# Two tiles of zn in two steps on two engines, and one tile of keys stacked earlier

## The diff under test

`zn`'s tiles 0 and 1 were one VectorE instruction each (less the mean, times `rstd`), after the statistics of all four tiles. Now VectorE subtracts their means right after the first half's variance, into a new tile `z_mid`, and ScalarE multiplies by `rstd`. VectorE takes tile 1 of `zn_T` out ahead of `zn`'s tiles 2 and 3. GpSimd's high part of the keys' first half, one instruction of 256 columns, becomes two of 128, tile 1 first; VectorE's low part is split likewise. VectorE makes the low part of tile 1 and stacks that tile ahead of the high and low parts of q's second half; the low part of tile 0 follows the stack of q. The counts of the semaphores are changed to match.

```diff
--- before.py
+++ after.py
@@ -94,6 +94,7 @@
         rstd = sb("rstd", [P, 2, NT])
 
         xn = sb("xn", [P, NT, D])
+        z_mid = sb("z_mid", [P, HTILES, D])
         zn = sb("zn", [P, NT, D])
         zn_T = sb("zn_T", [P, T])
         xn_T = sb("xn_T", [P, P + T])
@@ -168,7 +169,9 @@
         s_mv = sem("mean_var_done")
         s_var = sem("var_eps_done")
         s_rs = sem("rstd_done")
-        s_zn = sem("zn_tiles_done")
+        s_z_mid = sem("tiles_0_and_1_less_their_means_done")
+        s_zn_first = sem("zn_tiles_0_and_1_done")
+        s_zn = sem("zn_tiles_2_and_3_done")
         s_zn_ps = sem("zn_tiles_turned")
         s_zn_T_even = sem("zn_T_tiles_0_and_2_done")
         s_zn_T_odd = sem("zn_T_tiles_1_and_3_done")
@@ -322,7 +325,8 @@
             pool.wait_ge(s_q_all0, 1)
             nc.gpsimd.tensor_scalar(q_hi[:, half(0)], q_all[:, half(0)], low, 0.0, ALU.mult, ALU.add).then_inc(s_q_hi, 1)
             pool.wait_ge(s_k_all, 1)
-            nc.gpsimd.tensor_scalar(k_hi[:, half(0)], k_all[:, :], low, 0.0, ALU.mult, ALU.add).then_inc(s_k_hi0, 1)
+            for t in (1, 0):
+                nc.gpsimd.tensor_scalar(k_hi[:, tile(t)], k_all[:, tile(t)], low, 0.0, ALU.mult, ALU.add).then_inc(s_k_hi0, 1)
 
             pool.wait_ge(s_w, 16)
             nc.gpsimd.tensor_scalar(w_second[:, :], w_sb[:, W_SECOND, :], GROW, 0.0, ALU.mult, ALU.add)\
@@ -360,6 +364,10 @@
             act.wait_ge(s_z[0], 16)
             nc.scalar.activation(b_q[:, :], col_sb[:, C_BQ:C_BQ + 1 + NG], ACT.Copy, scale=GROW).then_inc(s_bias, 1)
 
+            act.wait_ge(s_rs, 1)
+            for t in range(HTILES):
+                act.wait_ge(s_z_mid, t + 1)
+                nc.scalar.activation(zn[:, t, :], z_mid[:, t, :], ACT.Copy, scale=rstd[:, 0, t:t + 1]).then_inc(s_zn_first, 1)
             for t in (0, 2):
                 act.wait_ge(s_zn_ps, t + 1)
                 nc.scalar.activation(zn_T[:, tile(t)], bank[:, t, 0:P], ACT.Identity, scale=ln_w, bias=ln_b)\
@@ -432,7 +440,7 @@
             def scores(m):
                 pe.wait_ge(s_probs, m + 1)
                 if m == 1:
-                    pe.wait_ge(s_k_pair, 2)
+                    pe.wait_ge(s_k_pair, 3)
                 first = step_bank(m)
                 if m == LAST:
                     for kt in range(NT):
@@ -522,7 +530,10 @@
             pe.wait_ge(s_ident, 2)
 
             def turn_zn(t):
-                pe.wait_ge(s_zn, t + 1)
+                if t < HTILES:
+                    pe.wait_ge(s_zn_first, t + 1)
+                else:
+                    pe.wait_ge(s_zn, t - HTILES + 1)
                 nc.tensor.transpose(bank[:, t, 0:P], zn[:, t, :], ident[:, :]).then_inc(s_zn_ps, 1)
 
             def first_q(i):
@@ -622,6 +633,11 @@
                 nc.vector.tensor_tensor(q_pair[:, half(i)], q_all[:, half(i)], q_hi[:, half(i)], ALU.subtract)\
                     .then_inc(s_q_pair, 1)
 
+            def k_low(t):
+                dve.wait_ge(s_k_hi0, HTILES - t)
+                nc.vector.tensor_tensor(k_pair[:, tile(t)], k_all[:, tile(t)], k_hi[:, tile(t)], ALU.subtract)\
+                    .then_inc(s_k_pair, 1)
+
             def stack(x, g, tokens, n):
 
                 pair, before, st, done = ((q_pair, s_q_pair, q_st, s_q_st), (k_pair, s_k_pair, k_st, s_k_st))[x]
@@ -677,19 +693,20 @@
                 dve.wait_ge(s_mv, (i + 1) * HTILES)
                 nc.vector.tensor_scalar(var_eps[:, 0, tiles_of(i)], mean_var[:, tiles_of(i), 1], 1.0 + EPS, EPS * EPS,
                                         ALU.mult, ALU.add).then_inc(s_var, 1)
+                if i == 0:
+                    for t in range(HTILES):
+                        nc.vector.tensor_scalar(z_mid[:, t, :], z_sb[:, t, :], mean_var[:, t, 0:1], None, ALU.subtract)\
+                            .then_inc(s_z_mid, 1)
 
             nc.vector.tensor_scalar(var_eps[:, 1, :], mean_var[:, :, 1], EPS, None, ALU.add).then_inc(s_var, 1)
             def norm(t):
                 nc.vector.tensor_scalar(zn[:, t, :], z_sb[:, t, :], mean_var[:, t, 0:1], rstd[:, 0, t:t + 1], ALU.subtract,
                                         ALU.mult).then_inc(s_zn, 1)
 
-            dve.wait_ge(s_rs, 1)
-            norm(0)
-            norm(1)
+            zn_turned(1)
             dve.wait_ge(s_rs, 2)
             norm(2)
             norm(3)
-            zn_turned(1)
             zn_turned(3)
 
             dve.wait_ge(s_k_ps, 1)
@@ -697,21 +714,21 @@
                 .then_inc(s_k_own, 1)
             nc.vector.tensor_scalar(k_all[:, :], bank[:, K_BANK[0], 0:HT], GROW, None, ALU.mult).then_inc(s_k_all, 1)
             q_low(0, s_q_hi)
+            dve.wait_ge(s_k_all, 1)
+            k_low(1)
+            stack(1, 0, tile(1), 1)
             dve.wait_ge(s_q_all1, 1)
             nc.vector.tensor_scalar(q_hi[:, half(1)], q_all[:, half(1)], low, None, ALU.mult).then_inc(s_q_hi1, 1)
             q_low(1, s_q_hi1)
-            dve.wait_ge(s_k_all, 1)
-            dve.wait_ge(s_k_hi0, 1)
-            nc.vector.tensor_tensor(k_pair[:, half(0)], k_all[:, :], k_hi[:, half(0)], ALU.subtract).then_inc(s_k_pair, 1)
             stack(0, 0, slice(0, T), 2)
-            stack(1, 0, tile(1), 1)
+            k_low(0)
             dve.wait_ge(s_k_ps, 2)
             nc.vector.tensor_scalar(k_hi[:, half(1)], bank[:, K_BANK[1], 0:HT], low, GROW, ALU.mult, ALU.mult)\
                 .then_inc(s_k_hi1, 1)
             dve.wait_ge(s_k_hi1, 1)
             nc.vector.scalar_tensor_tensor(k_pair[:, half(1)], bank[:, K_BANK[1], 0:HT], GROW, k_hi[:, half(1)], ALU.mult,
                                            ALU.subtract).then_inc(s_k_pair, 1)
-            stack(1, 0, half(1), 2)
+            stack(1, 0, half(1), 3)
 
             dve.wait_ge(s_v_ones, 1)
             dve.wait_ge(s_rows, 16)
@@ -720,7 +737,7 @@
                                     row_sb[:, 0:1, :].to_broadcast([P, NT, D]).rearrange("p t (h d) -> p t h d", h=H),
                                     ALU.add).then_inc(s_v, 1)
             stack(0, 1, slice(0, T), 2)
-            stack(1, 1, slice(0, T), 2)
+            stack(1, 1, slice(0, T), 3)
 
             dve.wait_ge(s_qk_ps, 1)
             for g2 in range(PAIR_G):
```

## The computation

```python
xn = layernorm(z)                                  # (z - mean) / sqrt(var + eps)
zn = layernorm(xn) * ln_w + ln_b
q, k, v = split(zn @ W_qkv + b_qkv)                # 16 heads of 8
attn = softmax(q @ k.T / sqrt(8))                  # per head, 512 x 512
a = xn + (attn @ v) @ W_proj + b_proj
x_prev = xn shifted by one token
xr, xk = (mu * xn + (1 - mu) * x_prev for mu in (mu_r, mu_k))
f = sigmoid(xr @ W_r.T) * (square(relu(xk @ W_k.T)) @ W_v.T)
out = z + a + f
```

## The kernel as it stood

| | |
|---|---|
| time, median of 3 runs | 49.28 us (47.97 to 49.52) |
| profiled execution, its own time | 47.5 us |
| its span on the slowest core (core 1) | 45.7 us |
| spans of the 8 cores | 44.9 to 45.7 us |
| busy: PE, DVE, ACT, POOL | 39.9, 27.1, 33.9, 17.4 us |
| share of the chain that ended last: ACT, PE, DMA, DVE, POOL | 48%, 28%, 7%, 4%, 2% |
| of it, ScalarE's exponentials (L383) | 41% |

### Its profile

How to read it: one execution, slowest core, us unless ns; L and a number is a source line. 1 busy time by engine, 2 the same in 40 slices (tenths; PEclk the granted TensorE clock), 3 DMA queues, 4 the chain that set the end, 5 groups by cost and what they waited for, 6 DMA issues and landing times.

```text
span 45.7 us, 889 instructions; the slowest of 8 cores (44.9 to 45.7 us)
## 1 busy us (share of the span) xinstructions
PE 39.9 (87%) x330; PEld 17.7 (39%) x330; DVE 27.1 (59%) x79; ACT 33.9 (74%) x33; POOL 17.4 (38%) x28
## 2 busy tenths in 40 slices
PE   3999089995999999999999999998999979889710
PEld 3998057532752111251223118265112224177400
DVE  0017976599879999269899749504700920099430
ACT  3810044669799999999999999999999898940400
POOL 3992740499998699600000069860000000000000
DMA  0392667200000000000000000000000000000032
GB/s 0 90 182 73 33 83 261 88 0 0 0 0 0 14 0 0 0 0 0 0 7 0 0 0 0 0 0 0 14 0 0 0 0 0 0 0 0 0 151 79
DMA packets 1011, 1.23 MB, mean 27 GB/s; under 512 B 112, under 2 KB 880, under 8 KB 1008
## 3 DMA queue, kind: packets, MB, share of 16 engines
q1 hardware_dynamic: 1008, 1.19, 12.1%
HBM read 0.93 MB, written 0.26 MB: 26 GB/s over the span
## 4 chain that ended last, share of the span: by engine, by line
ACT 48%; PE 28%; DMA 7%; issue 5%; DVE 4%; POOL 2%; SPq 1%; ACTq 0%; DVEq 0%
ACT probs L383 41%; PE bank L466 8%; DMA cols_z_sb<-cols_z 7%; PE bank L451 4%; ACT probs L392 3%; PE bank L481 3%; PE bank L534 2%; PE bank L531 2%; PE bank L475 2%; ACT probs L375 2%; PE bank L562 2%; POOL rstd L319 2%; PE bank L420 2%; ACT gate L387 2%; PE bank L526 1%
## 5 line engine op out<-in xcount | busy, mean ns | idle before, releaser
L383 ACT ACTIVATE probs<-bank 128x1536 f32<-128x1536 f32 (+3 forms) x21 | 25.9, 1360 | 0.5 <-PE bank L451 0.3
L466 PE MATMUL bank<-probs,v_sb 128*32 128x512 f32 (+1 forms) x128 | 16.0, 577 | 0.0
L451 PE MATMUL bank<-q_st,k_st 32*128 32x512 f16 (+1 forms) x60 | 7.9, 370 | 0.4 <-ACT probs L383 0.2
L451 PEld LDWEIGHTS bank<-q_st,k_st 32*128 32x128 f16 x60 | 2.1, 90 | 13.8 <-ACT probs L383 11.6
L651 DVE STREAM_TRANSPOSE o_T<-bank 128x512 f32<-128x512 f32 (+2 forms) x5 | 3.0, 601 | 7.4 <-PE bank L466 7.4
L516 PE MATMUL bank<-const-float32-0.0 128*128 128x128 f32 x22 | 4.3, 367 | 0.8 <-PEq L858 0.8
L516 PEld LDWEIGHTS bank<-const-float32-0.0 128*128 128x128 f32 x22 | 4.1, 282 | 0.7 <-issue 0.7
L347 POOL TENSOR_TENSOR k_act<-k_relu 128x512 f32<-128x512 f32 x1 | 1.0, 1041 | 7.7 <-DVE k_relu L747 7.7
L466 PEld LDWEIGHTS bank<-probs,v_sb 128*32 128x32 f32 x128 | 2.6, 108 | 3.4 <-issue 3.3
L365 ACT ACTIVATE zn_T<-bank,cols_z_sb 128x128 f32<-128x128 f32 x2 | 0.9, 458 | 3.0 <-PE bank L526 3.0
L336 POOL TENSOR_SCALAR xn<-cols_z_sb,mean_var,rstd 128x128 f32<-128x128 f32 x4 | 3.1, 786 | 0.0
(11 more groups left out here) (83 smaller groups left out, 55.0 us busy)
## 6 DMA issues: line engine op xcount, KB each, us to landing
w_sb<-w_rest SPq DMA_DIRECT2D x1, 384.0 KB, 4.3
out<-y_sb SPq DMA_DIRECT2D x1, 192.0 KB, 1.9
cols_z_sb<-cols_z SPq DMA_DIRECT2D x1, 136.0 KB, 2.5
cols_z_sb<-cols_z SPq DMA_DIRECT2D x1, 128.0 KB, 3.2
w_pair_sb<-w_first SPq DMA_DIRECT2D x1, 128.0 KB, 3.4
row_sb<-rows SPq DMA_DIRECT2D x1, 128.0 KB, 4.3
out<-y_sb SPq DMA_DIRECT2D x1, 64.0 KB, 1.7
```

What stands on the lines that cost most here:

```text
L383: nc.scalar.activation(probs[:, at:at + n, wide], bank[:, first:first + n, wide], ACT.Exp, scale=EXP_SCALE, bias=-SHIFT).then_inc(s_probs, 1)
L451: mm = nc.tensor.matmul(bank[:, first + i, wide], k_st[own, g, tile(kt)], q_st[own, g, wide], start=True, stop=True)
L466: mm = nc.tensor.matmul(bank[CW * j:CW * (j + 1), at, wide], v_sb[:, kt, GH * g + j, :], probs[:, slot(GH * u + j), wide], start=kt == 0, ...
```

## Forecast, written ahead of the run

The bound was the start-up chain from the second half's statistics to the scores, before ScalarE's unbroken exponentials. Plus 0.3 to 0.5, minus 0.05 to 0.1, made about plus 0.3 us: 49.5 us from 49.28, range 48.0 to 50.1.

## On the chip

Slower: a run takes 0.97% more time than it did.

The ratio of the new kernel's time to the old one's is 1.0097, with a 95% interval of 1.0076 to 1.0118: 0.97% slower, about 0.46 us. Each kernel was run 23 times; the medians are 48.19 us (47.88 to 49.47) after and 47.76 us (47.08 to 52.47) before. In some executions of either kernel one or two cores are slowed in their start-up and the time is 49 us or more: the comparisons here leave these out, two of the three runs behind the 49.28 us of before were of this kind by their times, and so was core 2 of the profiled execution of after, with a granted clock of 0.55 between 6.8 and 10.5 us against 1.00 on the other cores.

A forecast was written before the change was run, and what follows sets the result against it.

The forecast's parts named there:

- the two gains in the sum: Start-up: earlier norms of tiles 0 and 1, perhaps 0.05 us, and stacking keys first, 0 to 0.1 us; summed as minus 0.05 to 0.1.
- the three terms: Start-up: centrings plus 0.3 to 0.5 us; earlier tiles 0 and 1 minus perhaps 0.05; keys stacked first, gain 0 to 0.1.
- The step that failed: Stacks before the stacked exponentials: keys first makes q's stack last, about the same end, TensorE still setting 0.30 us; gain 0 to 0.1.
- ways to over 2% slower: Strongest: core 5's full 0.5 us counts and q's stack ends 0.5 us later, past TensorE's product: 50.3 us; chance 0.07.
- The step on the centrings: VectorE before the second half's statistics: two mean subtractions delay statistics and GpSimd's power about 0.3 us, 0.5 on core 5.
- The step "earlier tiles 0 and 1 gain perhaps 0.05 us": VectorE's norms of tiles 0 and 1, removed: hardly on the chain, as tiles 2 and 3 await GpSimd's power; gain perhaps 0.05 us.

The follow-up runs named there:

- run 23: Not a follow-up run but a count: each kernel was run 23 times; medians 48.19 us after and 47.76 us before, ratio 1.0097.

## Review

### Why the prediction missed: two waits that it had not followed, and a loss that fell on the wrong cores

The forecast was a loss of 0.3 us, called 0.6%, and a time of 49.5 us from 49.28, which is 0.45% by those two numbers (49.28 plus 0.3 is 49.6; the two gains in the sum also add up to 0.05 to 0.15 us, not to 0.1). Measured was a loss of 0.97%, interval 0.76 to 1.18%, about 0.46 us. The direction held; the size and two of the three terms did not. That the median after, 48.19 us, lies in the range of 48.0 to 50.1 is in part luck: the forecast set out from 49.28 us, the median of three runs, where 23 runs gave 47.76.

**Main cause.** The larger part of the loss is a wait of VectorE for GpSimd, in the stacking of the keys' tile 1 ahead of q's second half. In the profile of the new kernel ScalarE idles 0.35 us longer for it on seven of the eight cores, among them the one that was slowest in the old. With the stacking alone put into the old kernel, ScalarE idles 0.65 us ahead of the first exponentials of stacked scores instead of 0.30, and the time's ratio is 1.0125 (1.0021 to 1.0229). VectorE stands 0.35 us for GpSimd's high part of that tile, in the middle of the work on q that the scores also need. With the same instructions placed after q's high part, so that VectorE works during that wait, the idle time is 0.31 us and the ratio 1.0025 (0.9979 to 1.0070). The two intervals overlap; it is the idle time that tells the two kernels apart.

**The step that failed:** that stacking the keys first "moves the last stack from k to q, with about the same end", worth a gain of 0 to 0.1 us. It took the order of the instructions and not when their inputs exist. VectorE came to the keys' low part while GpSimd was still making the high part. The old order had q's high part there, which needs nothing of GpSimd. The last stack was ready 0.13 us ahead of the end of TensorE's second key product before, and 0.28 us behind it after. So the term was a loss of 0.35 us in place of a gain. Among its ways to over 2% slower the prediction named this one, q's stack 0.5 us later and past the product, behind a wait for GpSimd; counted from the first exponentials, q's stack did end 0.53 us later (1.52 to 2.05). It was left out of the sum.

**The step on the centrings, plus 0.3 to 0.5 us on each core's chain.** The subtraction of the means ahead of the second half's statistics delays these by 0.40 us where both halves have landed, within what was given. But it is not the only thing that holds the norms of tiles 2 and 3. In the new order VectorE takes tile 1 out of PSUM ahead of them, and that tile first goes over ScalarE and TensorE: VectorE idles 0.85 us for it, and the norms start 0.47 us after the power is done (6.06 to 6.53). Moving the centrings alone behind the second half's variance gains nothing: the first exponentials start 6.60 instead of 6.52 us after the core's first statistics, the moment at which VectorE begins on the first half of z. Taking tile 1 out of PSUM behind the norms, with the centrings left early, gives 6.40, and both moves together 6.08, against 6.01 in the old kernel. By the Trainium skill, PSUM — Partial Sum Buffer, section "Engine vs sequencer instructions", the queues of ScalarE, VectorE and GpSimd are strict FIFO; this case's traces agree, with VectorE idle for 0.85 us although the norms' input stood ready for the last 0.14 of them.

**The step "earlier tiles 0 and 1 gain perhaps 0.05 us".** On a core with early loads the gain was larger: TensorE turned tile 2 0.83 us later and the exponentials started only 0.53 later, 0.30 less, because the first q product no longer waits for tile 1 behind the norms. But the same order makes the norms wait, which costs 0.4 us more than the centrings do alone (0.83 less 0.40).

**What the sum left out: which core counts.** The time is that of the slowest core, and before, that was one whose second half of z landed late: 45.7 us of span beside 45.1 for the median core, and first exponentials 6.43 us after the first statistics instead of 6.01. The zn part of the change, which is the new way of `zn`'s tiles 0 and 1 without the stacking, delays cores with early loads by 0.51 us but has slack for a late load. The prediction gave the slowest core a delay of 0.3 us from the centrings; there the second half's statistics came 0.15 us later after the first (1.13 to 1.28). And in the new kernel the first exponentials come about 6.52 us after the first statistics on both kinds of core, so for a core as late as that one it costs 0.09 us. With the stacking's 0.35 that makes 0.44, near the measured 0.46; it is worked out from single cores. Over more executions, 15 of the old kernel and 12 of the new, the median core's span grew by 0.88 us on the mean and the slowest core's by 0.51, so that the slowest core stood 0.58 us over the median core before and 0.21 us after. By these means the zn part's share of the time is nearer 0.15 us. The zn part alone was timed at 1.0084 (0.9981 to 1.0188), too wide to show its share directly.

### What to carry to other kernels

Moving an instruction ahead in an in-order queue is safe only if its inputs exist when the queue reaches it; otherwise everything behind it waits. Follow the operand's whole way (here GpSimd for the keys, ScalarE and TensorE for tile 1) and compare its arrival with the place in the queue. Where two waits hold the same start, undoing one may gain nothing: undo each and then both. And with several cores and the slowest one counted, cost a change on the core that is late, and on an early one.

### What the runs showed of the hardware

The same VectorE instruction, q's high part (128x256, SBUF to SBUF), took 0.57 us in the old kernel, 0.47 us when placed next to GpSimd's two smaller instructions, and 0.34 us in the new kernel. In the old kernel it started during GpSimd's instruction on the keys' high part (8.67 to 9.38 us) and ended 0.15 us after it. In the second case it started during the first of the two (9.09 to 9.70 us) and ended 0.14 us after that one. In the new kernel GpSimd was done with the keys' high part. So beside it the instruction took up to 0.23 us longer, and part of what the new order lost in waiting it got back there. GpSimd's own two instructions of one size took 0.61 and 0.37 us in the new kernel, the longer one while VectorE made q's first low part; so part of VectorE's 0.36 us wait may come from such an overlap too.

By the Trainium skill, SBUF — State Buffer, section "SBUF: two separate sides", VectorE and GpSimd share a pair of ports, held by one of them for a whole instruction in some modes, while the other waits. The first two durations agree with that. The third, from 10.46 to 10.80 us, lay inside a GpSimd power of 128x4 (10.42 to 11.42 us) and was still the shortest; which of the two held the ports there no row shows, and no run here took GpSimd away to show the effect alone.

The second half of z, one load of 128 KB, had landed on most cores when VectorE was ready for it, on others up to 1.09 us later; which core was late changed from run to run.
